# Statistics of y: running sums over strips on GpSimd instead of transposes and batch-norm statistics

## The diff under test

y is no longer transposed for its statistics. GpSimd keeps, for each row of the image, column of the strip and channel, a running sum of y minus a pivot and a running sum of its square: for the first strip of an image two instructions write the sums, for each of the others two instructions compute the differences and the squares and two add them to the sums, all on 112x672 elements. The pivot is the mean of x plus the projection's bias for the channel; it is broadcast over rows by a matmul with the identity (`pivot_form`), evacuated by ScalarE (`pivot_out`) and copied by GpSimd. Once an image, in step 1 of the next one, TensorE adds the sums over rows and columns with 14 matmuls against a column of 1/12544 (`y_sums`), and VectorE turns them into mean and variance (`y_moments`). The transposes of y, the `bn_stats` of y, the aggregation of y's statistics and their copies are gone.

```diff
             x_bn = sbb("x_bn", [C, NW, 2, 6])
-            y_bn = sbb("y_bn", [C, NW, 2, 6])
-            y_agg_in = sbb("y_agg_in", [C, NW, 2, 6])
+
+            y_acc = sbb("y_acc", [H, 2, WS, C])
+            y_dev = sbb("y_dev", [H, 2, WS, C])
+            mean_col = sbb("mean_col", [H, 2])
+            y_sums_sb = sbb("y_sums_sb", [C, 4])
+            pivot_add = sbb("pivot_add", [C, 1])
+            pivot_bc = sbb("pivot_bc", [C, 128])
+            pivot_col = sbb("pivot_col", [C, 1])
+            pivot_next = sbb("pivot_next", [H, C])
+            pivot_row = sbb("pivot_row", [H, C])
...
+                def sum_strip(t, u, n, first):
+
+                    strip = y_strip[u][:, :, :]
+                    row = pivot_row[:, :].unsqueeze(1).broadcast_to([H, WS, C])
+                    if first:
+                        pool.wait_ge(pivot_evac, n + 1)
+                        if not (isinstance(n, int) and n == 0):
+                            pool.wait_ge(y_summed, 4 * t)
+                        pool.sem_inc(pivot_const, 1)
+                        nc.gpsimd.tensor_copy(pivot_row[:, :], pivot_next[:, :]).then_inc(pivot_kept, 1)
+                        pool.wait_ge(pivot_kept, n + 1)
+                        if not (isinstance(n, int) and n == 0):
+                            pool.wait_ge(y_sums_mm, n)
+                        pool.wait_ge(y_done, 2 * (t + 1))
+                        nc.gpsimd.tensor_tensor(y_acc[:, 0], strip, row, ALU.subtract).then_inc(y_summed, 2)
+                        pool.wait_ge(y_summed, 4 * t + 2)
+                        nc.gpsimd.tensor_tensor(y_acc[:, 1], y_acc[:, 0], y_acc[:, 0], ALU.mult).then_inc(y_summed, 2)
+                    else:
+                        pool.wait_ge(y_summed, 4 * t)
+                        pool.wait_ge(y_done, 2 * (t + 1))
+                        nc.gpsimd.tensor_tensor(y_dev[:, 0], strip, row, ALU.subtract).then_inc(y_summed, 1)
+                        pool.wait_ge(y_summed, 4 * t + 1)
+                        nc.gpsimd.tensor_tensor(y_dev[:, 1], y_dev[:, 0], y_dev[:, 0], ALU.mult).then_inc(y_summed, 1)
+                        nc.gpsimd.tensor_tensor(y_acc[:, 0], y_acc[:, 0], y_dev[:, 0], ALU.add).then_inc(y_summed, 1)
+                        pool.wait_ge(y_summed, 4 * t + 2)
+                        nc.gpsimd.tensor_tensor(y_acc[:, 1], y_acc[:, 1], y_dev[:, 1], ALU.add).then_inc(y_summed, 1)
+
                 def step(n, j, u, prev, ahead):
                     t = n * NW + j
                     for i in range(NCH):
                         subtract(t, i)
+                    if prev:
+                        if isinstance(j, int) and j == 0:
+                            sum_strip(t - 1, 1 - u, n - 1, False)
+                        else:
+                            sum_strip(t - 1, 1 - u, n, isinstance(j, int) and j == 1)
...
+                sum_strip(NI * NW - 1, 1, NI - 1, False)
...
                         rows_out(n)
+                        if more:
+                            pivot_out(n + 1)
...
+                def pivot_out(n):
+                    act.wait_ge(pivot_mm, n + 1)
+                    if not (isinstance(n, int) and n == 0):
+                        act.wait_ge(pivot_kept, n)
+                    nc.scalar.activation(pivot_next[:, :], ps_scores[0:H, 0, ROWS:ROWS + C], ACT.Copy).then_inc(pivot_evac, 1)
...
-                def y_statistics(t, slot):
-                    for b, wn in enumerate((4, WS - 4)):
-                        dve.wait_ge(yT_done, 2 * t + b + 1)
-                        nc.vector.bn_stats(y_bn[:, bass.ds(slot, 1), b, :].rearrange("c a s -> c (a s)"),
-                                           bk(3 + b)[0:C, 0:H * wn]).then_inc(y_stats, 1)
-
-
                 def channel_statistics(i, s, of_x):
 
-                    nc.vector.tensor_copy(y_agg_in[:, NW - 1, :, :], y_bn[:, 0, :, :]).then_inc(agg_copy, 1)
                     if of_x:
                         dve.wait_ge(x_stats, 2 * s)
-                        nc.vector.memset(carrier[:, :], 0.0)
-                    nc.vector.bn_aggr(mv[:, 0, :], x_bn[:, :, :, :].rearrange("c a b s -> c (a b s)")).then_inc(agg_copy, 1)
-                    dve.wait_ge(agg_copy, 7 * i + 2)
                     nc.vector.memset(carrier[:, :], 0.0)
-                    nc.vector.bn_aggr(mv[:, 1, :], y_agg_in[:, :, :, :].rearrange("c a b s -> c (a b s)")).then_inc(agg_dve, 1)
+                    nc.vector.bn_aggr(mv[:, 0, :], x_bn[:, :, :, :].rearrange("c a b s -> c (a b s)")).then_inc(agg_dve, 1)
+
+                def y_moments(n):
+
+                    dve.wait_ge(y_sums_mm, n + 1)
+                    nc.vector.tensor_copy(y_sums_sb[:, :], ps_scores[0:C, 0, 496:500]).then_inc(y_moments_done, 1)
+                    dve.wait_ge(y_moments_done, 5 * n + 1)
+                    nc.vector.tensor_tensor(mv[:, 1, 0:1], y_sums_sb[:, 0:1], pivot_col[:, :], ALU.add).then_inc(y_moments_done, 1)
+                    nc.vector.tensor_tensor(y_sums_sb[:, 1:2], y_sums_sb[:, 0:1], y_sums_sb[:, 0:1], ALU.mult).then_inc(y_moments_done, 1)
+                    dve.wait_ge(y_moments_done, 5 * n + 3)
+                    nc.vector.tensor_tensor(mv[:, 1, 1:2], y_sums_sb[:, 2:3], y_sums_sb[:, 1:2], ALU.subtract).then_inc(y_moments_done, 1)
+                    nc.vector.tensor_copy(pivot_col[:, :], pivot_bc[:, 0:1]).then_inc(y_moments_done, 1)
 
                 def channel_spread(i):
 
                     dve.wait_ge(agg_pe, 2 * i + 1)
                     nc.vector.tensor_copy(stat[:, 0, :], ps_scores[0:C, 0, 500:502]).then_inc(agg_copy, 1)
                     nc.vector.tensor_tensor(dev[:, :], mv[:, :, 0], ps_scores[0:C, 0, 500:502], ALU.subtract).then_inc(agg_copy, 1)
...
-                def keep_y_statistics(i, t):
-
-                    if t is not None:
-                        dve.wait_ge(y_stats, 2 * t)
-                    nc.vector.tensor_copy(y_agg_in[:, 0:NW - 1, :, :], y_bn[:, 1:NW, :, :]).then_inc(agg_copy, 1)
-
                 def broadcast_y_statistics(i):
                     dve.wait_ge(norm_ready, i + 1)
                     nc.vector.tensor_copy(stat_bc[:, :, :], stat[:, :, 1:2].broadcast_to([C, 3, 128])).then_inc(agg_copy, 1)
-
-                def all_statistics(i, s, t, of_x):
+                    nc.vector.tensor_tensor(pivot_bc[:, :], stat[:, 0, 0:1].broadcast_to([C, 128]),
+                                            pivot_add[:, :].broadcast_to([C, 128]), ALU.add).then_inc(agg_copy, 1)
+
+                def all_statistics(i, s, of_x):
                     channel_statistics(i, s, of_x)
...
                         dve.wait_ge(y_stored[u], y_count(*last, u))
+                        dve.wait_ge(y_summed, 4 * (t - 2) + 1)
...
+                    if isinstance(j, int) and j == 1 and not (isinstance(n, int) and n == 0):
+                        y_moments(n - 1)
                     normalise_out(t, 0, 7)
                     if ahead and not end_near:
                         x_statistics(t + NW + 1, ahead_of(n, j)[1])
                     if end_near:
                         group_variance(n + 1)
-                    if prev:
-                        y_statistics(t - 1, j)
                     if end_near:
                         scale_and_shift(n + 1)
                         broadcast_y_statistics(n + 1)
-                    if last:
-                        keep_y_statistics(n + 1, t)
...
+                def y_sums(n):
+
+                    pe.wait_ge(y_summed, 4 * NW * (n + 1))
+                    for s in range(2):
+                        for w in range(WS):
+                            mm = nc.tensor.matmul(ps_scores[0:C, 0, 496 + 2 * s:498 + 2 * s], y_acc[:, s, w, :], mean_col[:, :],
+                                                  start=w == 0, stop=w == WS - 1)
+                    mm.then_inc(y_sums_mm, 1)
+
+                def pivot_form(i):
+                    pe.wait_ge(agg_copy, 5 * i + 5)
+                    nc.tensor.matmul(ps_scores[0:H, 0, ROWS:ROWS + C], pivot_bc[:, 0:H], ident[0:C, 0:C], start=True, stop=True).then_inc(pivot_mm, 1)
+
...
                         transpose_o(1, 5)
-                    if prev and not (isinstance(t, int) and t == 1):
-                        pe.wait_ge(y_stats, 2 * (t - 1))
                     values()
...
                     pe.wait_ge(bias_added, NCH * (t + 1))
                     if last:
+                        if more:
+                            pivot_form(n + 1)
                         row_forms(n + 1)
...
                         group_means(n + 1)
+                    if isinstance(j, int) and j == 1 and not (isinstance(n, int) and n == 0):
+                        y_sums(n - 1)
                     pe.wait_ge(exp_done, 2 * NCH * (t + 1))
                     transpose_p(1)
                     transpose_p2(1)
                     if end_near:
                         group_spreads(n + 1)
-                    if more:
```

(57 more changed lines are left out.)

## What the kernel has to compute

```python
# x: (32, 112, 112, 96) float32
def _gn(v, G=32, eps=1e-5):             # per image and group of 3 channels
    g = v.reshape(B_, H_, W_, G, C_ // G)
    m = jnp.mean(g, axis=(1, 2, 4), keepdims=True)
    s = jnp.var(g, axis=(1, 2, 4), keepdims=True)
    return ((g - m) / jnp.sqrt(s + eps)).reshape(v.shape)

# layer 0: 7x7 shifted-window attention with 3 heads on _gn(x)
y = x + _L0_conv_ref(_gn(x), qkv_w, qkv_b, proj_w, proj_b, bias_table)
# layer 1: 5x5 depthwise convolution, used as a gate, on _gn(y)
out = y + _L1_conv_ref(_gn(y), kernel, alpha, bias)
```

## Baseline

| What | us |
|---|---|
| median of 3 runs | 9482.13 (9482.08 to 9495.17) |
| the profiled execution, its own time | 9482.5 |
| its span in the profile | 9480.6 |
| TensorE busy | 8270.1 (87%) |
| TensorE weight loads (they overlap the matmuls) | 6953.9 (73%) |
| VectorE busy | 6990.8 (74%) |
| ScalarE busy | 6257.1 (66%) |
| GpSimd busy | 2286.2 (24%) |

### Its profile

The page is one execution under the profiler, slowest core; times in us unless marked ns, Lnnn a source line. Parts: engine busy times, 40 slices in busy tenths (PEclk is TensorE's granted clock), DMA queues, the critical chain, the costliest instruction groups (busy, mean ns, idle before and its releaser), DMA issues. The chain is left out here.

```text
span 9480.6 us, 301322 instructions
## 1 busy us (share of the span) xinstructions
PE 8270.1 (87%) x102736; PEld 6953.9 (73%) x102736; DVE 6990.8 (74%) x14306; ACT 6257.1 (66%) x14899; POOL 2286.2 (24%) x2140
## 2 busy tenths in 40 slices
PE   7999999999999999999999999999999577777776
PEld 6777777777777777777777777777777466666665
DVE  7888888888888888888888888888888444444343
ACT  5666666666666666666666666666666477777776
POOL 1211111111111111111111111111121155544444
PEclk9999999999999999999999999999999789888888
DMA  3222222222222222222222222222222488888887
GB/s 120 72 67 70 67 69 68 69 66 67 69 67 68 67 68 69 68 69 68 66 70 68 67 68 68 69 70 67 69 72 56 126 179 178 180 179 176 174 180 160
DMA packets 1097165, 874.35 MB, mean 92 GB/s; under 512 B 958885, under 2 KB 981976, under 8 KB 1091844
## 3 DMA queue, kind: packets, MB, share of 16 engines
q1 hardware_dynamic: 1092868, 850.63, 37.1%
q0 software_dynamic: 3584, 13.69, 0.4%
HBM read 509.56 MB, written 355.49 MB: 91 GB/s over the span
## 5 line engine op out<-in xcount | busy, mean ns | idle before, releaser
L420 POOL TENSOR_TENSOR t_sb<-t_sb,mx 113x441 f32<-113x441 f32 (+1 forms) x1536 | 1275.8, 844 | 5690.4 <-DVE mx L664 5690.4
L1097 PE MATMUL bank<-z,band 128*64 128x112 f32 x24576 | 1415.9, 272 | 580.0 <-ACT z L1074 439.7
L1097 PEld LDWEIGHTS bank<-z,band 128*64 128x64 f32 x24576 | 1276.0, 144 | 719.9 <-ACT z L1074 566.1
L1074 ACT ACTIVATE z<-y_img,rows 128x116 f32<-128x116 f32 x3072 | 1482.0, 583 | 452.7 <-DMA y_img<-y_patch 396.6
L487 ACT ACTIVATE p<-t_sb 113x294 f32<-113x294 f32 (+1 forms) x1536 | 646.1, 421 | 1550.5 <-POOL t_sb L420 1537.9
L801 PE MATMUL ps_scores<-k_sb,q_sb 96*49 96x147 f32 x16384 | 1308.8, 301 | 116.7 <-issue 115.0
L1127 DVE SCALAR_TENSOR_TENSOR gated_z<-bank,small,z 128x464 f32<-128x464 f32 x768 | 538.1, 701 | 1145.5 <-PE bank L1097 1133.9
L1106 POOL TENSOR_TENSOR y_img<-gated_z,y_img 128x464 f32<-128x464 f32 x512 | 955.4, 1893 | 1024.1 <-DVE gated_z L1127 1023.9
L801 PEld LDWEIGHTS ps_scores<-k_sb,q_sb 96*49 96x49 f32 x16384 | 1029.6, 129 | 215.3 <-issue 210.5
L657 DVE TENSOR_TENSOR t_sb<-ps_scores,bias_sb 113x441 f32<-113x441 f32 (+1 forms) x1536 | 859.1, 559 | 195.3 <-PE ps_scores L801 184.8
L832 PEld LDWEIGHTS bank<-v,pt 113*49 113x49 f32 x16384 | 790.7, 126 | 205.7 <-issue 111.6
(11 more groups left out here) (92 smaller groups left out, 13685.0 us busy)
## 6 DMA issues: line engine op xcount, KB each, us to landing
y_img<-y_patch SPq DMA_DIRECT2D x128, 1392.0 KB, 21.8
out<-y_img SPq DMA_DIRECT2D x512, 294.0 KB
xres<-in_x SPq DMA_DIRECT2D x485, 252.0 KB
xin<-in_x SPq DMA_DIRECT2D x470, 252.0 KB
y_patch<-y_strip SPq DMA_DIRECT2D x1152, 70.9 KB
y_patch<-y_strip SPq DMA_DIRECT2D x384, 73.5 KB
y_patch<-y_strip SPq DMA_DIRECT2D x288, 60.8 KB
xres<-in_x SPq DMA_DIRECT2D x485, 34.1 KB
```

Of the source, the lines that this page charges most:

```text
L420: nc.gpsimd.tensor_tensor(t_sb[0:PAIRP, p0:p1], t_sb[0:PAIRP, p0:p1], mx[0:PAIRP, p0:p1].unsqueeze(3).broadcast_to([PAIRP, p1 - p0, NH, TOK]),
L1074: zz = nc.scalar.activation(z[g % 3][:, i, :], img[:, c, :], ACT.Identity, bias=rows[u][:, 2, c:c + 1], scale=rows[u][:, 1, c:c + 1])
L1097: mm = nc.tensor.matmul(conv_bank(g)[rows_, BLK * i + b0:BLK * i + b0 + OUTB], band[:, block, CG * g + i, rows_], z[g % 3][:, i, NWB * blo ...
```

## On the chip

Slower: a run takes 0.69% more time than it did.

The changed kernel takes 9545.99 us (median; 9535.82 to 9552.53), beside 9482.1 us before: a ratio of 1.0069, with a 95% interval of 1.0047 to 1.0091. It is slower by about 64 us, not faster by 77.

A forecast was written before the change was run, and what follows sets the result against it. It took TensorE's program order to set the end of the first phase. Gains of 130 and 64 us less costs of 112 and 10 made about 70 us faster: 9405 us, range 9320 to 9490, chance of faster 0.70.

The forecast's parts named there:

- the price of step 1: Step 1 of each image: 14 added matmuls about 3 us, with VectorE's small moments about 3.5 us an image, 112 us lost.
- the ordinary steps: About 14 steps in each of 32 images: without y's seven transposes on TensorE each is 0.3 us shorter, 130 us gained.
- Step 14: Step 14 of each image: one aggregation of 1.01 us and transposes at a lower clock go, about 2 us, 64 us gained.
- GpSimd's sums: GpSimd in an ordinary step: four instructions take 5.8 us, with waits about 6.3, and fit into 8.2 us free.
- the way in which the forecast feared to lose: Sums at the convolution additions' rate take 11 us, delay each next subtraction 2.8 us, time near 10,840 us; slower: chance 0.20.
- the pivot's matmul and evacuation: Forming the pivot on TensorE and evacuating it: some 0.3 us, 10 us lost in all.

## Afterwards

### Why the prediction was wrong

**The main cause.** The time rose because of what the change does once an image, in step 1 (the strips of an image count from 0, and step 1 lasts from strip 1 to strip 2): 14 matmuls of two columns that add the sums over rows, and the moments behind them. With that part left out and all else of the change in place the kernel took 9344.6 us; with it 9546. It costs 6.4 us in each image, about 200 us, while all the rest of the change gained about 132 us against the kernel before (9344.6 against 9476.7 measured beside it).

**The step that failed: the price of step 1.** The prediction took 3 us for the matmuls, from the time of the projection, and half a microsecond for the moments: 3.5 us an image, 112 us. The matmuls themselves were priced well (2.7 us). Three things behind them were missed. The runs part them in the time from strip 1 to strip 3 of an image, which is 33.16 us in the changed kernel and 26.72 without this part:

- *A collision of VectorE and GpSimd, 1.76 us, 1.39 of it in two small operations.* GpSimd starts the first sum of the next image as soon as the matmuls have read the old one, at the moment when VectorE forms the moments. In most images VectorE's multiplication of one element in each partition then takes about 1592 ns instead of 148, and ends when the GpSimd instruction ends; in the others the subtraction behind it is stretched. With GpSimd waiting for the moments first, both small operations took 148 and 155 ns on average, and the kernel 9513.4 us. The operations that stretched read both inputs from SBUF; the normalisation, which reads one input from PSUM, took 0.56 us beside GpSimd or not. That is how the Trainium skill's page "SBUF — State Buffer", section "SBUF: two separate sides", has it: GpSimd shares a pair of ports with VectorE, an operation with two SBUF inputs needs it, and whoever comes second is blocked for the whole instruction. The trace agrees: 148 ns alone, 1592 ns behind a GpSimd instruction that began 0.02 us earlier.
- *VectorE's small operations ahead of the output that TensorE waits for, 0.56 us.* With these put behind the normalisation as well, the kernel took 9492.3 us.
- *TensorE's clock, 1.96 us.* While TensorE works through 28 instructions of two columns, busy without a gap, or up to 2.6 us behind them, the granted clock falls from 1.00 to 0.50, from 2.4 to 1.2 GHz, and stays there for 6.8 or 10.2 us; transposes and scores take up to 1.8 times as long. That TensorE waits afterwards is not what makes it fall: with the wait gone it fell in 30 of 31 images, though for 6.1 us an image instead of 8.2. With 32 columns in the same number of instructions, 2.56 us, the clock stayed full, and the kernel took 9413.5 us, 79 us less, and 0.6% less than the kernel before. The Trainium skill's page "TensorE: Matmul & The Clock Gate", section "What's actually happening", says that the throttled clock is the default and that activity releases it. The traces show both levels; the clock fell behind instructions of two columns although TensorE was recorded as busy throughout, and stayed full with 32.

What is left, 2.16 us an image, are the matmuls and the copy behind them.

**The second term that was off: the ordinary steps.** The prediction expected each of 14 ordinary steps to become 0.3 us shorter, since the seven transposes of y no longer stand in front of those of the normalised output: 4.2 us an image, 130 us. The saving was there, 0.32 us, but only in every second step: the steps now alternate between 13.32 and 13.66 us, where all took 13.64. Where TensorE begins a new pass of its loop over two strips, the next scores come 0.92 us after the normalised output, against 0.58 inside a pass; in the kernel before they came 0.89 to 1.04 us after it (medians) in all these steps, behind the transposes of y. With TensorE's loop written over four strips the delay moved to every fourth step and the others fell to 13.32. What TensorE does in the 0.34 us, and whether the kernel before had the same delay hidden behind the transposes, is not shown. So the steps from strip 3 to strip 14 gained 1.80 us an image, and those from 1 to 3, without the sums over rows, another 0.55: 2.35 instead of 4.2, near 75 us instead of 130.

**What held.** Step 14 gained 1.79 us by the aggregation and the transposes that are gone, forecast as 2; with the transposes and the batch-norm statistics alone taken out of the kernel before it gained 0.69. GpSimd's sums take 6.13 us of the 8.2 that GpSimd had free in an ordinary step and delay nothing there: the way in which the forecast feared to lose, sums of 11 us that push back every subtraction, did not come. In the kernel before with nothing done but the removal of the transposes and their statistics, the ordinary steps had the same length as with GpSimd's sums (148.57 and 148.61 us from strip 3 to strip 14).

**What stays open.** Step 15, in which TensorE goes back to the start of its loop over images, took 0.93 us more in the changed kernel, where the pivot's matmul and evacuation had been priced at 0.3. TensorE stands there for 3.8 to 4.0 us on average in every variant, waiting for no other engine; each time a packet of the DMA queue named `instruction` lands about 2 us before it goes on, so it probably waits for its instructions. The clock's falls around the end of an image also moved: in the steps 14, 15 and 0 it was at half for 5.1, 3.4 and 2.8 us before and is for 4.2, 6.3 and 1.6 us in the changed kernel (means over images 2 to 28). That goes with a loss in step 15 and a gain in the two others, but no run parts the clock from the pivot's own work. With the transposes and statistics simply removed and nothing put in their place, TensorE stood for another 2.2 us there. From strip 0 to strip 1 the changed kernel gained 0.79 us an image, which the prediction did not price.

### What to carry to other kernels

Price a new piece of work by what it does to the engines around it, not by its own time alone: 2.7 us of narrow matmuls and the moments behind them cost 6.4 us, since the clock halved for the work that followed and GpSimd was released at the moment when VectorE was on the critical path. Where a reduction on TensorE has few columns, try the same instructions with more of them, and look at the granted clock in the stretch behind. When work is taken from in front of a wait, look at the loop's end separately from its middle; a saving found in one step need not be there in the next.

### What was not expected of the hardware

- The granted clock fell to 0.50 while TensorE was recorded as busy for 1.00 of every stretch, with 28 instructions of two columns; with 32 columns in the same instructions it stayed at 1.00, even where TensorE then stood idle for 0.45 us.
- A VectorE operation on 96x1 elements took 1592 ns beside a GpSimd instruction and 148 ns without it; the profile shows it as busy all that time.
- The 28 matmul instructions took 2.56 us with 32 columns and, at the full clock, 2.54 us with two: 16 times the columns cost 0.02 us here.
- GpSimd took 1.61 us to add or subtract two operands of 112x672 and 1.31 us to multiply a tile by itself (whether the operation or the one tile makes the difference was not tried), 2.4 and 1.9 ns an element, against 1893 ns for 464 elements (4.1 ns each) of the strided additions in the convolution.
- TensorE's pause of 3.8 to 4.0 us at the end of its loop over images ends 1.9 to 2.3 us after a packet on the `instruction` DMA queue has landed, in every run.
